# Start of the projection stage: table conversion behind the weight splits, first unit by chunks, later key requests for the second batch

### What does this kernel compute?

```python
q = jnp.einsum('bsd,ed->bse', x, Wq).reshape(bsz, seqlen, HQ, D)   # 32 heads of 128
k = jnp.einsum('bsd,ed->bse', x, Wk).reshape(bsz, seqlen, HK, D)   # 8 heads
v = jnp.einsum('bsd,ed->bse', x, Wv).reshape(bsz, seqlen, HK, D)
q, k = _rope(_rmsnorm(q, q_norm_w), pos), _rope(_rmsnorm(k, k_norm_w), pos)
kc = k_cache[block_table].reshape(bsz, L, HK, D)                   # 16 pages of 32 keys
vc = v_cache[block_table].reshape(bsz, L, HK, D)
# softmax attention over cached and new keys, then the product with Wo; added to x
```

### Which lines change?

The table is requested before the weights of head 1. Its conversion to byte offsets moves on VectorE from the front of its program to behind the four low splits of head 0. TensorE's first unit goes over the chunks in the outer loop and the two groups of columns in the inner one, and waits for each chunk's low split in turn; before, it waited for all four and went over the columns in the outer loop. The 16 key pages of batch 1 are requested two at a time beside the value pages of batch 0, during the next-to-last head (the first eight units of the last pair of heads), instead of all at the start.

```diff
--- before.py
+++ after.py
@@ -898,9 +898,9 @@
             def _(sp):
                 for s in range(2):
                     sp.sem_inc(stored[s], STORED_AT_FIRST)
+                sp.dma_start(table[:], inp["itok_Bx16_0_63"].rearrange("(a b) j -> a (b j)", a=1)).then_inc(ids_in, 16)
                 load_head(sp, inp, 1, wn[1][:], w_in[1])
 
-                sp.dma_start(table[:], inp["itok_Bx16_0_63"].rearrange("(a b) j -> a (b j)", a=1)).then_inc(ids_in, 16)
                 sp.wait_ge(offsets_made, 1)
 
                 def body(it, j, tail):
@@ -928,6 +928,7 @@
                     if tail and slot == 0:
 
                         for i in range(2 * t, 2 * t + 2):
+                            load_key_page(sp, inp, kT[1], i, pages1[i], k_in[1])
                             if i < NPP - ACT_PAGES:
                                 load_value_page(sp, inp, vc[0], i, pages0[i], v_in[0])
                             else:
@@ -942,8 +943,6 @@
                 pages1 = pages_of(nc, table, 1, 0, NPP, mybir.EngineType.SP)
                 for i in range(NPP):
                     load_key_page(sp, inp, kT[0], i, pages0[i], k_in[0])
-                for i in range(NPP):
-                    load_key_page(sp, inp, kT[1], i, pages1[i], k_in[1])
                 for slot in range(2):
                     sp.sem_inc(o_stored[slot], 16)
                 loop(sp, body)
@@ -1206,8 +1205,17 @@
                                               wt_lo[slot][:, k, cols], k == 0, k == KC - 1)
                     last.then_inc(mm_done, 1)
 
-                pe.wait_ge(w_lo_done, KC)
-                multiply(0)
+                def multiply_first():
+
+                    tok = slice(0, P)
+                    for k in range(KC):
+                        pe.wait_ge(w_lo_done, k + 1)
+                        for out, cols in ((pps[0][:, 0:QW], slice(0, QW)), (pps[0][:, QW:WE], slice(QW, WE))):
+                            last = three_pass(pe, out, xT_hi[:, k, tok], xT_lo[:, k, tok], wt_hi[0][:, k, cols],
+                                              wt_lo[0][:, k, cols], k == 0, k == KC - 1)
+                    last.then_inc(mm_done, 1)
+
+                multiply_first()
                 multiply(1)
 
                 def body(it, j, tail):
@@ -1310,8 +1318,6 @@
             def _(dve):
                 v = nc.vector
 
-                dve.wait_ge(ids_in, 16)
-                v.tensor_scalar(table[:], table[:], float(PAGE_BYTES), None, ALU.mult).then_inc(offsets_made, 1)
                 for a in (first_ps, *ps):
                     v.memset(a[:, 1, KB:KA], 0.0).then_inc(padded, 1)
                 v.tensor_copy(lens[:], len_i[:]).then_inc(lens_ready, 1)
@@ -1403,6 +1409,8 @@
 
                 for k in range(KC):
                     split_lo(k, 0, k + 1)
+                dve.wait_ge(ids_in, 16)
+                v.tensor_scalar(table[:], table[:], float(PAGE_BYTES), None, ALU.mult).then_inc(offsets_made, 1)
 
                 def rope(j, n):
```

### Where does the old version spend its time?

The page is one execution under the profiler, slowest core; times in us unless marked ns, Lnnn a source line. Parts: engine busy times, 40 slices in busy tenths (PEclk is TensorE's granted clock), DMA queues, the critical chain, the costliest instruction groups (busy, mean ns, idle before and its releaser), DMA issues.

```text
span 1222.6 us, 27884 instructions
## 1 busy us (share of the span) xinstructions
PE 1175.3 (96%) x8138; PEld 1035.8 (85%) x8138; DVE 857.2 (70%) x1748; ACT 686.8 (56%) x1646; POOL 737.2 (60%) x569
## 2 busy tenths in 40 slices
PE   7985999999999989999999999999999999799998
PEld 5732888888888889999999999999999997578887
DVE  7575577777777787878887778887787888622222
ACT  4154344444444477777777777777777777212121
POOL 1210699999999955555555555655555556644443
PEclk9998999999999999999999999999999999899999
DMA  9355743454434579999999999999999999467674
GB/s 346 113 175 192 224 133 88 129 140 131 137 82 132 156 200 297 306 299 295 302 292 300 302 300 295 297 295 295 305 296 300 297 314 345 156 211 219 209 221 121
DMA packets 253873, 282.62 MB, mean 231 GB/s; under 512 B 56037, under 2 KB 208613, under 8 KB 253830
## 3 DMA queue, kind: packets, MB, share of 16 engines
q1 hardware_dynamic: 237318, 233.52, 65.2%
q10 hardware_dynamic: 16512, 48.58, 13.0%
HBM read 235.74 MB, written 46.27 MB: 231 GB/s over the span
## 4 chain that ended last, share of the span: by engine, by line
PE 80%; DVE 4%; DMA 2%; issue 1%; ACT 1%; ACTq 1%; POOL 1%; SPq 0%; DVEq 0%; POOLq 0%
PE pa_pair L1188 17%; PE pa_pair L109 16%; PE pa_pair L110 16%; PE pa_pair L111 16%; PE pa_pt L1163 9%; PE pa_pair L1195 3%; PE pa_pair L1241 3%; DMA all_room_a<-inv_scratch 2%; DVE out_wo_lo L1470 1%; DVE out_o_lo L1486 1%; POOL all_room_a L1120 1%; PE pa_pt L1169 1%; DMA all_table<-in_itok_Bx 0%; ACTq L578 0%; ACTq L602 0%
## 5 line engine op out<-in xcount | busy, mean ns | idle before, releaser
L1555 ACT ACTIVATE att_prob<-att_neg,att_nmax 128x544 f32<-128x544 f32 x256 | 192.2, 751 | 115.4 <-DVE att_nmax L1322 89.5
L1322 DVE CUSTOM_DVE_ANT_1 att_neg<-att_mask,pa_pair 128x576 f32<-128x576 f32 x255 | 191.5, 751 | 81.8 <-PE pa_pair L111 77.8
L1105 POOL TENSOR_TENSOR att_k_lo<-all_room_a,att_k_hi 128x544 fp32r<-128x544 f32 x123 | 165.8, 1349 | 136.4 <-ACT att_k_hi L1581 136.4
L1105 POOL TENSOR_TENSOR att_k_lo<-att_kT,att_k_hi 128x544 fp32r<-128x544 f32 x128 | 173.8, 1358 | 106.3 <-ACT att_k_hi L1581 106.3
L1374 DVE COPY att_pT<-pa_pt 128x512 f32<-128x512 f32 x256 | 175.8, 687 | 29.6 <-PE pa_pt L1163 29.6
L109 PE MATMUL pa_pair<-prj_wt_hi,early_xT_lo 128*128 128x512 f32 (+1 forms) x512 | 180.2, 352 | 12.2 <-DVE prj_wt_lo L1384 12.2
L110 PE MATMUL pa_pair<-prj_wt_lo,early_xT_hi 128*128 128x512 f32 (+1 forms) x512 | 174.7, 341 | 0.0
L111 PE MATMUL pa_pair<-prj_wt_hi,early_xT_hi 128*128 128x512 f32 (+1 forms) x512 | 173.2, 338 | 0.0
L109 PE MATMUL pa_pair<-att_k_hi,att_q_lo 128*128 128x288 f32 x510 | 168.5, 330 | 1.2 <-POOLq L1109 1.2
L1163 PE MATMUL pa_pt<-all_ident,att_prob 128*128 128x128 f32 x1024 | 157.1, 276 | 0.2 <-DVE att_pT L1374 0.2
L110 PE MATMUL pa_pair<-att_k_lo,att_q_hi 128*128 128x288 f32 x510 | 147.0, 288 | 0.0
(11 more groups left out here) (160 smaller groups left out, 2660.6 us busy)
## 6 DMA issues: line engine op xcount, KB each, us to landing
all_room_a<-in_k_cache_t SPq DMA_DIRECT2D x256, 128.0 KB, 6.0
att_kT<-in_k_cache_t SPq DMA_DIRECT2D x256, 128.0 KB, 6.6
all_room_b<-in_L_cond_v_cache SPq DMA_DIRECT2D x136, 128.0 KB, 4.1
q_scratch<-prj_qst SPq DMA_DIRECT2D x64, 256.0 KB
att_vc<-in_L_cond_v_cache SPq DMA_DIRECT2D x128, 128.0 KB, 4.1
att_vc<-in_L_cond_v_cache ACTq DMA_DIRECT2D x128, 128.0 KB, 5.0
all_room_a<-o_scratch SPq DMA_DIRECT2D x32, 512.0 KB, 3.7
all_room_a<-inv_scratch SPq DMA_DIRECT2D x32, 512.0 KB, 5.5
```

The lines of the kernel that those rows point to most:

```text
L1105: g.tensor_tensor(k_lo[j % SPLITS][:], kT[j // HK % 2][:, :, j % HK, :], f32(k_hi[j % SPLITS][:]), ALU.subtract).then_inc(k_split, 1)
L1322: v.tensor_tensor_reduce(halves[0], halves[1], scores_of(j, n)[:, :, 0:KA], 1.0, 3.0e38, ALU.add, ALU.min, nmax[j % 2][:]).then_inc(maxed, 1)
L1555: act.activation(prob[j // GROUP % 2][:, j % GROUP, :], neg[j % 2][:, 0:KEYS], ACT.Exp, bias=nmax[j % 2][:, 0:1], scale=-1.0, accum_out=to ...
```

### How fast was the old version?

| | |
|---|---|
| median of 3 runs | 1225.14 us (1222.73 to 1232.68) |
| profiled execution | 1224.41 us, span 1222.6 us |
| granted TensorE clock, mean | 0.99 |
| TensorE busy | 1175.3 us, 96% |
| VectorE busy | 857.2 us, 70% |
| ScalarE busy | 686.8 us, 56% |
| GpSimd busy | 737.2 us, 60% |

### What did the forecast say?

It took the projections to be bound by TensorE, never idle once started. Starting 8.5 us earlier, with a first unit of 6.2 to 7.0 us, gains 8.5 to 9.3 us: 1225.1 - 9 = 1216 us, range 1212.5 to 1220.

### Did it help?

The edit saved 0.83% of the run time.

The changed kernel takes 1214.84 us, the median of 6 runs (1212.85 to 1217.25), against 1225.62 us for the kernel before, also 6 runs. The ratio is 0.9917, with a 95% interval of 0.9888 to 0.9947, so the gain is 10.8 us by the medians, 7 to 14 us by the interval (1225.62 times 0.0053 and 0.0112). The profiled execution took 1215.28 us, its span is 1213.5 us, 9.1 us under the span of before.

A forecast was written before the change was run, and what follows sets the result against it.

The forecast's parts named there:

- The wait for the table: Start of projections: VectorE waits 6.73 us for the block table, landing behind a head of weights, ahead of the low splits.
- The start by chunks: First unit of projections: waiting per chunk, TensorE may start near 113.6 us, 8.5 us earlier, with no chunk waited for.
- The clock: First unit of projections: clock still falls to 1.2 GHz near 113.9 us, making the gain 8.5 to 9.3 us.
- The term for the first unit: TensorE's first projection unit takes 6.2 to 7.0 us to its first reader, against 7.0 us before.
- The price of the clock if spared: First unit of projections: without the clock's fall, the gain would be 11.1 us.
- the earlier start is carried whole to the end: Projections after the first unit: TensorE is never idle there, so the earlier start should reach the end whole.
- the move of the sixteen key requests: Next-to-last head: the moved requests find the transfer engines a third busy; the first batch's keys are requested no later.
- its strongest way to end slower: SyncE's four pages and three stores per unit delay stores; ScalarE waits, eight units stretch 2 us each, giving 1232 us.
- The sum: Whole kernel: 1225.1 - 9 = 1216 us, range 1212.5 to 1220.
- The term of 8.5 to 9.3 us: Start of projections: gain from the earlier start with a first unit of 6.2 to 7.0 us, the clock still falling.

### Why the prediction held in its time, and where its reasoning missed

The main cause of the gain: TensorE starts the first unit of the projections 8.4 us sooner after its last work of the stage before (idle 3.85 us instead of 12.24 us), because its first matmul no longer stands behind the block table and all four low splits, and nothing later takes it back. In the two profiled executions that unit was also 1.0 us shorter (6.01 us instead of 7.02 us). From the first weight split to the first exponential the changed kernel takes 312.9 us, the kernel before 322.2 us: 9.3 us, where the spans of the two executions differ by 9.1 us and the medians by 10.8 us (1214.84 and 1225.62 us).

**The wait for the table.** The prediction said that VectorE loses its time because the block table lands behind a whole head of weights. That held. With the request for the table first and the conversion still ahead of the splits, the table was there 1.45 us after its request instead of 5.8 us, TensorE idled 4.83 us, and the kernel took 1217.04 us. The Trainium skill, "DMA: Bandwidth & Descriptors", section "Queues, rings and completion order", says that each engine for transfers consumes the descriptors of a queue in ring order; these two landing times agree with it.

**The start by chunks.** The prediction put the start at 113.6 us, 3.8 us after TensorE's last work, and had no chunk waited for. TensorE idled 3.85 us, and no later chunk was waited for. With one wait for all four low splits put back, TensorE idled 6.46 us and the projections took 316.3 us, 3.4 us more than with the change; the kernel took 1219.41 us.

**The clock.** The prediction expected the clock to fall all the same, near 113.9 us as in the kernel before, and a first unit of 6.2 to 7.0 us. It fell near 113.0 us, just before TensorE started, was at its lower level for some 3.3 us of the unit, and the unit took 6.01 us, just under that range. The Trainium skill, "TensorE: Matmul & The Clock Gate", section "What's actually happening", says that the clock depends on how busy the array has been and knows two levels. The trace agrees: the windows of 1 us read 0.50 from 113 to 116 us and 1.00 behind 117 us, and the fall comes at the end of 3.85 us of idle time. That the unit came out 1.0 us shorter is not the change's to claim: with the key pages requested at the start and all else of the change kept, the same idle time of 3.85 us was followed by a unit of 7.23 us. The term for the first unit was right in kind, and its size is luck of the execution.

**The price of the clock if spared.** The prediction gave 11.1 us for the gain without a fall. Its own terms, 8.5 us of earlier start and 7.0 less 4.18 us for the unit, give 11.3 us. Nothing else hangs on it.

**What the reasoning left out: the second batch's keys.** The prediction said that the earlier start is carried whole to the end because TensorE is never idle in the projections of the kernel before. With the whole change it was carried: the 64 units take 298.7 us from the first reader of the first to that of the last, exactly as before. But the reason given does not suffice. The prediction weighed the move of the sixteen key requests only as a possible cost at their new place, where late stores and ScalarE's wait for its staging buffers were its strongest way to end slower. There the move cost nothing; that same chain of waits appeared where the requests had stood. With everything else of the change kept and the 32 key pages requested at the start, the kernel took 1224.47 us, 0.9991 of the kernel before (0.9960 to 1.0022), and in a second trial 1227.01 us, 0.9984 (0.9945 to 1.0022), where the change had 0.9917 (0.9888 to 0.9947). In the round of the first trial it was also 7.4 us over the kernel that differs from the change only in converting the table ahead of the splits (1217.04 us).

SyncE takes about 0.5 us per page. In the kernel before it was through with the pages at 136.1 us and the first unit was staged for its store at 139.6 us, 3.5 us to spare:

```profile
128.56 7.50 SPq L596 DMA_DIRECT2D att_kT<-in_k_cache_t  x16
...
139.29 0.27 ACT L1626 ACTIVATE prj_qst<-pa_pair 128x128 f32<-128x128 f32 x1
...
139.73 0.42 SPq L922 DMA_DIRECT2D q_scratch<-prj_qst  x1
```

The changed kernel has its first unit 10 us earlier and the page requests only 2.5 us. With all 32 pages at the start, SyncE was still at them when the first unit was staged: the first store went out 5.1 us after it (6.2 us in the second trial), close behind 1.5 MB of weights. ScalarE waited 5.2 us (6.4 us) for a staging buffer, TensorE 2.3 us (3.5 us), and the clock fell once more behind it: the units took 302.9 and 304.9 us, 4.2 and 6.2 us more. The kernel before with the wait by chunks alone shows the same in small: with the first unit some 2.5 us early the first store went out 1.5 us late, ScalarE waited 3.2 us and TensorE 0.4 us. Moving the keys in the kernel before, alone, gave nothing in the projections (321.8 us against 322.2 us). So the move is no gain by itself, and it is the condition under which most of the rest is one.

**The sum.** The predicted 1216 us stood 1.2 us from the measured 1214.84 us. The term of 8.5 to 9.3 us measured 9.3 us, at its upper end through the short first unit; 0.7 us came ahead of the stage, where nothing was changed, and attention gave 1.2 us back in the profiled execution. Attention took from 588.6 to 592.2 us in the eight profiles, with no edit in it, so I give that term no cause. That the total came so close is in part luck.

**What stays open.** With all keys at the start the ratios stand 0.0074 and 0.0067 above that of the change, 9 and 8 us. The projections explain 5.4 and 6.3 us of it (318.3 and 319.2 us against 312.9 us): 4.2 and 6.2 us the wait and the clock behind it, 1.2 us in the first trial the longer first unit. In both profiles the stage also began later than with the change, by 4.5 and 2.8 us, in code ahead of it that is the same. The kernel before with the keys moved alone began the stage at 114.7 us, 2.9 us later than the kernel before itself (111.8 us), so this varies; whether it leans one way with the kernel was not settled. Two of ten executions in each trial took only 1215.0 to 1218.3 us, and no profile shows one of them. How much of the stores' lateness is the order of SyncE's requests and how much the load on the transfer engines was not separated. The wait by chunks alone, 2.4 us quicker in the projections, did not show in its time (1228.46 us, 1.0014 of the kernel before, 0.9984 to 1.0043).

### What carries over to other kernels?

When a stage is moved earlier, list what else its first steps need from each in-order queue, and when: a queue that had 3.5 us to spare (136.1 against 139.6 us here) is short once the work comes 10 us sooner, and the slack has to be moved along with the work. A small transfer that everything waits for goes ahead of a large one on the same queue (1.45 us against 5.8 us to be there). A gain of 2 to 3 us in a kernel whose runs spread by 10 us is better read between marks inside the trace than from the median, and from more than one profile: the first unit alone took 6.01 and 7.23 us behind the same idle time.

### What did the runs show of the hardware that was not expected?

- Stores issued behind a head's load were late: in the kernel with all keys at the start the issue of one store of 64 KB took 2.82 us (144.05 us) and of another 1.60 us (141.57 us), while most take 0.4 to 0.6 us. The transfer engines were busy throughout the stretch:

```profile
144.00:148.00 4.00, 3.36 (x21) 2.82 (x19) 1.35 (x3) 0.00 (x0) 2.84 (x3) 1.00 1.06 318
```

- One wait of 2.32 us of TensorE came with 4.2 us more by the last unit, and one of 3.51 us with 6.2 us. The granted clock was 0.86 and 0.72 in the two windows of 4 us around and behind the first of these waits, so part of what a wait costs comes after it.

- The idle time ahead of the first unit does not set the unit's length. Idle times of 3.85, 3.85, 4.83, 6.03, 6.46, 11.27, 12.24 and 14.21 us were followed by units of 6.01, 7.23, 6.2, 6.11, 6.77, 6.46, 7.02 and 6.59 us; the moment at which the clock fell and rose again differed from execution to execution.
